# Softmax denominators of six of sixteen attention heads made directly on ScalarE

**Profile.** How to read it: one execution, slowest core, us unless ns; L and a number is a source line. 1 busy time by engine, 2 the same in 40 slices (tenths; PEclk the granted TensorE clock), 3 DMA queues, 4 the chain that set the end, 5 groups by cost and what they waited for, 6 DMA issues and landing times.

```text
span 438.7 us, 7113 instructions; the slowest of 8 cores (435.0 to 438.7 us)
## 1 busy us (share of the span) xinstructions
PE 423.2 (96%) x2711; PEld 274.1 (62%) x2711; DVE 372.5 (85%) x641; ACT 264.7 (60%) x420; POOL 69.0 (16%) x78
## 2 busy tenths in 40 slices
PE   7989899999999999999999999999999899998996
PEld 7879874445545545454554554555545488988896
DVE  4796989899888998687898998888989796989694
ACT  1846459599888778585866857868577013333300
POOL 2063150200000500000000200000500002635250
PEclk9999999999999999999999999999999999999899
DMA  5950011021130220301303023032011200000011
GB/s 153 274 188 2 1 38 63 0 96 44 55 96 5 94 93 5 99 30 68 94 3 96 4 96 97 0 96 90 9 49 31 67 2 0 1 2 0 1 49 48
DMA packets 9265, 24.58 MB, mean 56 GB/s; under 512 B 2320, under 2 KB 3088, under 8 KB 9232
## 3 DMA queue, kind: packets, MB, share of 16 engines
q1 hardware_dynamic: 9088, 24.13, 17.1%
q10 hardware_dynamic: 144, 0.01, 0.0%
HBM read 22.95 MB, written 1.18 MB: 55 GB/s over the span
## 4 chain that ended last, share of the span: by engine, by line
PE 82%; DVE 9%; issue 2%; ACT 1%; DVEq 0%
PE ps L1489 49%; PE ps L1497 13%; PE ps L1620 7%; PE ps L1604 3%; PE ps L1583 3%; DVE tiles L723 3%; PE ps L1385 2%; PE ps L1361 1%; DVE x_all L749 1%; PE ps L1417 1%; DVE stats L547 1%; PE ps L1399 1%; PE ps L1510 0%; PE ps L1459 0%; ACT h_t L1042 0%
## 5 line engine op out<-in xcount | busy, mean ns | idle before, releaser
L1489 PE MATMUL ps<-tiles,v 128*128 128x512 f32 x512 | 229.4, 596 | 0.0
L723 DVE SCALAR_TENSOR_TENSOR tiles<-r_row,batch_cols,mask_gt 128x1024 f32<-128x1024 f32 x127 | 159.6, 1285 | 26.1 <-PE ps L1489 26.1
L1489 PEld LDWEIGHTS ps<-tiles,v 128*128 128x128 f32 x512 | 93.8, 190 | 105.3 <-issue 102.2
L1216 ACT ACTIVATE sign<-r_row,batch_cols 128x1024 bf16<-128x1024 f32 x128 | 136.4, 1140 | 30.2 <-PE ps L1604 28.6
L1497 PE MATMUL ps<-v,tiles 128*128 128x129 f32 x768 | 91.6, 277 | 1.9 <-DVE tiles L723 1.6
L1497 PEld LDWEIGHTS ps<-v,tiles 128*128 128x128 f32 x768 | 88.1, 192 | 4.4 <-issue 3.4
L436 POOL TENSOR_TENSOR rstd<-var_eps,minus_half 128x8 f32<-128x8 f32 x8 | 17.2, 2150 | 196.1 <-DVE var_eps L558 174.4
L1224 ACT ACTIVATE z<-ps 128x1024 f32<-128x1024 f32 x15 | 15.4, 1025 | 35.6 <-issue 24.1
L1204 ACT ACTIVATE v<-h,batch_cols 128x128 f32<-128x128 f32 x120 | 36.7, 392 | 0.0
L1620 PEld LDWEIGHTS ps<-w_heads,work_t 128*128 128x128 f32 x256 | 30.8, 192 | 9.5 <-issue 9.5
L723 DVE SCALAR_TENSOR_TENSOR tiles<-r_row,q,mask_gt 128x1024 f32<-128x1024 f32 x28 | 35.8, 1305 | 0.4
(11 more groups left out here) (167 smaller groups left out, 346.4 us busy)
## 6 DMA issues: line engine op xcount, KB each, us to landing
scale_row<-scales_d SPq DMA_DIRECT2D x16, 512.0 KB, 4.1
r_row<-row_exps_d SPq DMA_DIRECT2D x15, 512.0 KB, 4.9
tiles<-adj_t_in SPq DMA_DIRECT2D x7, 512.0 KB, 10.9
scales_d<-scale_t SPq DMA_DIRECT2D x64, 1.0 KB
out<-x_all SPq DMA_DIRECT2D x4, 256.0 KB, 2.0
x_all<-x_in SPq DMA_DIRECT2D x2, 256.0 KB, 4.5
work_t<-adj_t_in SPq DMA_DIRECT2D x1, 512.0 KB, 4.7
x_all<-x_in SPq DMA_DIRECT2D x1, 512.0 KB, 9.6
```

What stands on the lines that cost most here:

```text
L723: nc.vector.scalar_tensor_tensor(tiles[:, k, :], r_row[:, m % ROWS, :], q_j, mask[:, k, :], ALU.max, ALU.mult).then_inc(tile_ready, 1)
L1216: nc.scalar.activation(sign[:, k, :], r_row[:, m % ROWS, :], ACT.Sign, bias=batch_cols[:, b, MINUS_Q, k, hd:hd + 1]).then_inc(sign_ready, 1)
L1489: last = nc.tensor.matmul(acc_t(m, half), v[:, m % 2, k, 0:D], tiles[:, k, half * HALF:(half + 1) * HALF], start=(k == 0), stop=(k == T - 1))
```

**Timings so far.**

| | before |
|---|---|
| time, median of 3 runs | 439.02 us (438.72 to 440.08) |
| the profiled execution's own time | 440.54 us |
| its span | 438.7 us |
| TensorE (PE) busy in it | 423.2 us, 96% |
| VectorE (DVE) busy | 372.5 us, 85% |
| ScalarE (ACT) busy | 264.7 us, 60% |
| chain of work that ended last | PE 82%, DVE 9%, issue 2%, ACT 1% |
| cores | spans 435.0 to 438.7 us, granted clock 0.994 to 1.000 |

**Reference program.**

```python
s1 = jnp.einsum('hbnd,hd->hbn', hW, a1)
s2 = jnp.einsum('hbnd,hd->hbn', hW, a2)
e = s1[..., :, None] + s2[..., None, :]
e = jax.nn.leaky_relu(e, ALPHA)            # ALPHA = 0.2
e = jax.nn.softmax(e, axis=-1)             # over all 1024 sources, not masked
att = jnp.where(adj > 0, e, jnp.float32(NEG_BIG))
out_h = jax.nn.sigmoid(jnp.einsum('hbnm,hbmd->hbnd', att, hW))
out = jnp.einsum('hbnd,h->bnd', out_h, avg_w[0]) + avg_b[0]
```

**Patch.** Heads 5, 7, 9, 11, 13 and 15 (of 0 to 15) are "direct". They have no signs, no sign sums on TensorE and no combining of sums on VectorE. In their place a DRAM row with one score for each source is spread over the partitions, and for each of eight blocks of 128 targets ScalarE makes a leaky relu of row plus target score (`leaky_row`) and then the exponential of it, whose sum over the 1024 sources is written out by the same call (`sum_exps`). The steps of a direct head stand on ScalarE in three blocks: three at the end of the head ahead of it, two at its start, and three after the tanh. The scaling of a direct head's values moves from ScalarE (eight small instructions) to VectorE (one). The squares of the mask, formerly one in each of eight heads, now stand in heads 1 to 4. The transposed rows of scores have twice the width.

```diff
@@ -86,6 +86,28 @@
 FIRST_SCALE_AT = 3
 ROWS = 3
+
+DIRECT = tuple(FIRST_HEAD + i for i in (5, 7, 9, 11, 13, 15))
+SIGN_HEADS = HEAD_MAPS - len(DIRECT)
+
+DEN_BLOCKS = {False: (0, 0, 3), True: (3, 5, T)}
+
+DEN_ROW_AFTER = {4: 1, 6: 2, 8: 3, 10: 4, 12: 5}
+
+SQUARES_AT = {1: (0, 2), 2: (2, 3), 3: (3, 6), 4: (6, 8)}
+
+def is_direct(m):
+    return m in DIRECT
+
+def sign_index(m):
+
+    return m - FIRST_HEAD - sum(d < m for d in DIRECT)
 
 def is_head(m):
...
@@ -211,7 +233,12 @@
         scale, scale_t = sb("scale", [P, SQ]), sb("scale_t", [P, SQ])
         scale_row = sb("scale_row", [P, 2, N])
 
-        row_exps_d = nc.dram_tensor("row_exps_d", (B, H, N), FP32, kind="Internal").ap()
+
+        row_bias, den_bias = sb("row_bias", [P, B, T, H]), sb("den_bias", [P, B, T, H])
+        leaky_pair = work[:].rearrange("p t d -> p (t d)"), sb("leaky", [P, N])[:]
+        dens_direct = sb("dens_direct", [P, 2, T])
+
+        row_exps_d = nc.dram_tensor("row_exps_d", (B, 2, H, N), FP32, kind="Internal").ap()
         scales_d = nc.dram_tensor("scales_d", (B * H, T, P), FP32, kind="Internal").ap()
 
         ps = ctx.enter_context(nc.psum_tensor("ps", [P, 8, HALF], FP32))
...
@@ -350,7 +379,11 @@
         def wait_row_free(eng, m):
 
             wait_for(eng, tile_ready, T * (m - ROWS + 1))
-            wait_for(eng, sign_ready, T * min(m - FIRST_HEAD - ROWS + 1, HEAD_MAPS))
+            wait_for(eng, sign_ready, T * sign_index(min(m - ROWS, LAST_HEAD) + 1))
+
+        def den_row(d):
+
+            return h_t[:, 0 if d in (0, 2) else 1]
 
         def empty(m):
             return empty_ne if masked_layer(m) == 3 else empty_gt
...
@@ -385,14 +418,23 @@
             sp.dma_start(avg_b[:], avg_b_h).then_inc(heads_loaded, 16)
             def store_row_exps(b):
                 sp.wait_ge(row_exps_ready, b + 1)
-                sp.dma_start(row_exps_d[b].rearrange("h (t p) -> (h t) p", p=P), head_rows[:]).then_inc(row_exps_out, 16)
+                sp.dma_start(row_exps_d[b].rearrange("c h (t p) -> (c h t) p", p=P), head_rows[:]).then_inc(row_exps_out, 16)
                 sp.wait_ge(row_exps_out, 16 * (b + 1))
 
             def spread_row(m):
 
                 b, hd = batch_of(m), head_of(m)
                 wait_row_free(sp, m)
-                sp.dma_start(r_row[:, m % ROWS, :], row_exps_d[b, hd:hd + 1].to_broadcast([P, N])).then_inc(row_in[m % ROWS], 16)
+                sp.dma_start(r_row[:, m % ROWS, :], row_exps_d[b, 0, hd:hd + 1].to_broadcast([P, N])).then_inc(row_in[m % ROWS], 16)
+
+            def spread_den_row(d):
+
+                b, hd = batch_of(DIRECT[d]), head_of(DIRECT[d])
+                if d < 2:
+                    sp.wait_ge(cols_done, d + 1)
+                else:
+                    sp.wait_ge(direct_den, T * (d - 1 if d in (2, 3) else d))
+                sp.dma_start(den_row(d), row_exps_d[b, 1, hd:hd + 1].to_broadcast([P, N])).then_inc(den_row_in[d % 2], 16)
 
             def spread_scale(m):
 
...
@@ -409,12 +451,15 @@
             store_row_exps(0)
             spread_row(FIRST_HEAD + 1)
             spread_row(FIRST_HEAD + 2)
+            spread_den_row(0)
             for m in range(FIRST_HEAD, LAST_HEAD + 1):
                 spread_scale(m)
                 if m == FIRST_HEAD + 5:
                     store_row_exps(1)
                 if m + 3 <= LAST_HEAD:
                     spread_row(m + 3)
+                if m - FIRST_HEAD in DEN_ROW_AFTER:
+                    spread_den_row(DEN_ROW_AFTER[m - FIRST_HEAD])
             for m in (MAPS - 2, MAPS - 1):
                 b = batch_of(m)
                 for half in range(2):
...
@@ -767,21 +812,33 @@
             def head_scale(m):
 
                 i, b, hd = m - FIRST_HEAD, batch_of(m), head_of(m)
-                dve.wait_ge(sign_used, T * (i + 1))
+                si = sign_index(m)
+                if is_direct(m):
+                    d = DIRECT.index(m)
+                    dve.wait_ge(direct_den, T * (d + 1))
+                    nc.vector.tensor_scalar(minus_den[:], dens_direct[:, d % 2], -2.0, None, ALU.mult).then_inc(head_den, 1)
+                    scale_from_den(m)
+                    return
+                dve.wait_ge(sign_used, T * (si + 1))
                 if hd == 0:
                     nc.vector.tensor_reduce(totals[:].rearrange("p h c -> p (h c)"),
                                             totals_ps.rearrange("p (t w) -> p t w", w=3), AX_X, ALU.add)
 
                 nc.vector.transpose(sums_turned[:].rearrange("p t s -> p (t s)"), sums_ps).then_inc(sums_read, 1)
-                dve.wait_ge(sums_read, i + 1)
+                dve.wait_ge(sums_read, si + 1)
                 nc.vector.tensor_reduce(sums[:], sums_turned[:, :, 0:6].rearrange("p t (c w) -> p t c w", w=3), AX_X,
                                         ALU.add).then_inc(sums_added, 1)
-                dve.wait_ge(sums_added, i + 1)
+                dve.wait_ge(sums_added, si + 1)
                 nc.vector.scalar_tensor_tensor(high[:], sums[:, :, 0], totals[:, hd, 0:1], batch_cols[:, b, R, :, hd],
                                                ALU.add, ALU.mult).then_inc(high_ready, 1)
-                dve.wait_ge(high_ready, i + 1)
+                dve.wait_ge(high_ready, si + 1)
                 nc.vector.scalar_tensor_tensor(minus_den[:], sums[:, :, 1], totals[:, hd, 1:2], high[:],
                                                ALU.subtract, ALU.subtract).then_inc(head_den, 1)
+                scale_from_den(m)
+
+            def scale_from_den(m):
+
+                i = m - FIRST_HEAD
                 dve.wait_ge(head_den, i + 1)
 
                 if i == 0:
...
@@ -790,6 +847,15 @@
                 dve.wait_ge(head_recip, i + 1)
                 wait_for(dve, scale_out, 16 * QUADS * i)
                 nc.vector.transpose(scale_t[:], scale[:]).then_inc(scale_ready, 1)
+
+            def direct_values(m):
+
+                b, hd = batch_of(m), head_of(m)
+                dve.wait_ge(exps_ready, b + 1)
+                dve.wait_ge(h_ready, b + 1)
+                dve.wait_ge(tile_used, T * (m - 1))
+                nc.vector.tensor_tensor(v[:, m % 2, :, 0:D], h[:, b], batch_cols[:, b, U, :, hd].unsqueeze(2).to_broadcast([P, T, D]),
+                                        ALU.mult).then_inc(direct_v_ready, 1)
 
             def head_work(m):
 
...
@@ -873,6 +939,11 @@
                 dve.wait_ge(half_args, b + 1)
                 nc.vector.tensor_scalar(args[:, 0], args[:, 0], SHIFT, None, ALU.add)
                 nc.vector.tensor_scalar(args[:, 1:3], args[:, 1:3], -SHIFT, None, ALU.add).then_inc(head_args, 1)
+                dve.wait_ge(head_args, b + 1)
+                wait_for(dve, rows_done, b)
+                nc.vector.tensor_copy(head_r[:, 1].rearrange("p h t -> p t h"), args[:, 0])
+                nc.vector.tensor_scalar(row_bias[:, b], tops[:], T_MAX, -SHIFT, ALU.min, ALU.add)
+                nc.vector.tensor_scalar(den_bias[:, b], tops[:], T_MAX, -SLOPE, ALU.min, ALU.mult).then_inc(den_args, 1)
 
             def make_selects():
 
...
@@ -961,6 +1032,8 @@
                         exponents(2)
                     if k == 1 and m - 3 >= FIRST_HEAD:
                         weigh(m - 3)
+                    if k == T - 1 and is_direct(m + 1):
+                        direct_values(m + 1)
                     if k == WORK_AT and m > FIRST_HEAD + 1:
                         head_work(m - 2)
                     if k == (FIRST_SCALE_AT if m == FIRST_HEAD + 1 else SCALE_AT) and m > FIRST_HEAD:
...
@@ -1212,9 +1285,36 @@
                     if hd == 0:
                         act.wait_ge(weights_split, b + 1)
 
-                wait_for(act, sign_used, T * (i - 1) + k + 1)
+                wait_for(act, sign_used, T * (sign_index(m) - 1) + k + 1)
                 nc.scalar.activation(sign[:, k, :], r_row[:, m % ROWS, :], ACT.Sign,
                                      bias=batch_cols[:, b, MINUS_Q, k, hd:hd + 1]).then_inc(sign_ready, 1)
+
+            def leaky_row(m, it):
+
+                b, hd, d = batch_of(m), head_of(m), DIRECT.index(m)
+                if it == 0:
+                    act.wait_ge(den_row_in[d % 2], 16 * (d // 2 + 1))
+                    act.wait_ge(den_args, b + 1)
+                wait_for(act, direct_den, T * d + it - 1)
+                nc.scalar.activation(leaky_pair[it % 2], den_row(d), ACT.Prelu, bias=row_bias[:, b, it, hd:hd + 1],
+                                     alpha=SLOPE).then_inc(leaky_made, 1)
+
+            def sum_exps(m, it):
+
+                b, hd, d = batch_of(m), head_of(m), DIRECT.index(m)
+                if it == 0 and d >= 2:
+                    act.wait_ge(head_den, DIRECT[d - 2] - FIRST_HEAD + 1)
+                act.wait_ge(leaky_made, T * d + it + 1)
+                nc.scalar.activation(leaky_pair[it % 2], leaky_pair[it % 2], ACT.Exp, bias=den_bias[:, b, it, hd:hd + 1],
+                                     accum_out=dens_direct[:, d % 2, it:it + 1]).then_inc(direct_den, 1)
```

(56 more changed lines are left out.)

**Outcome.** Faster: a run takes 1.1% less time than it did.

| | before | after |
|---|---|---|
| time, median of 5 and of 6 runs | 439.14 us (438.72 to 440.08) | 434.45 us (433.73 to 435.71) |
| ratio | | 0.9894, 95% interval 0.9873 to 0.9916 |
| span of the profiled execution | 438.7 us | 431.9 us |
| first product of head 0 to last product of head 15, each core | 289.6 us | 284.2 us on five cores, 284.3, 284.5 and 284.8 on the others |

A forecast was written before the change was run, and what follows sets the result against it. TensorE was taken to bound the heads' stage; 439.0 - 6.3 for sign sums + 0.5 given back at the last head = 433.2 us. The stated prediction was 433.4 us, range 431.5 to 442.

The forecast's parts named there:

- The price of the sums: TensorE in the heads' stage: dropping six heads' sign sums, 1.05 us each, saves 6.3 us.
- VectorE, put at nothing on balance: VectorE in direct heads: gains value scaling, 1.23 us, loses a transpose and three small operations, about 1.1 us.
- The loss at the last head: Last head: about 0.5 us given back, as its denominators now come later than its signs did.
- The sum over sources: ScalarE's direct-head exponentials: summing and waiting for the pass before estimated at 0.3 us each, 12 us for forty.
- 94%: ScalarE between 170 and 344 us: predicted about 94% busy with the direct heads' passes and sums.
- the strongest rival: ScalarE's exponentials: sum and wait over 0.7 us each, VectorE blocks on denominators, time near 443 us; slower 0.21.

**Why the prediction was right, and where a step of it was not.**

The forecast was 433.4 us with a range of 431.5 to 442, faster; the kernel took 434.45 us where it had taken 439.14, ratio 0.9894 (0.9873 to 0.9916). The forecast's own sum, 439.0 - 6.3 + 0.5, gives 433.2; the 0.2 us more have no term.

**The main cause** is that TensorE, the bound of the heads' stage, no longer does the sign sums of six heads. With 32 products of the same shapes a head put back into the changed kernel, and nothing else, the stage from the first head's products to the last head's went from 284.2 back to 288.9 us (it was 289.6 before the change), and the kernel took 438.0 us against 439.0 for the kernel before.

**The price of the sums, 1.05 us a head and 6.3 us for six,** held for the work removed: TensorE is busy 6.5 us less in the stage, 1.09 a head. But only five heads' sums lay on the path. In the last head VectorE sets the pace: the projection made there reads `work_t`, which VectorE writes behind its other work. There the sums on TensorE fill what is otherwise a wait: with them put back the projection waited 0.23 us for `work_t`, without them 1.39 us. The last head still gained, through VectorE. From VectorE's first tile after its last wait for TensorE to the projection it was 335.77 to 347.62 us before and is 330.05 to 340.84 after, 11.85 against 10.79 us. In between VectorE works on the last head's denominators, which stand ahead of `work_t` in its order, and there the combining of the sums (a transpose, a reduce and two small operations, 343.23 to 344.47 us) gave way to a single small operation, 337.50 to 337.69 us:

```profile
337.50 0.16 DVE L819 TENSOR_SCALAR minus_den<-dens_direct 128x8 f32<-128x8 f32 x1
337.69 0.20 DVE L846 RECIPROCAL scale<-minus_den 128x8 f32<-128x8 f32 x1
337.93 0.21 DVE L849 STREAM_TRANSPOSE scale_t<-scale 128x32 f32<-128x32 f32 x1
338.14 1.23 DVE L871 TENSOR_TENSOR work_t<-ps,scale_row 128x1024 f32<-128x1024 f32 x1
339.46 1.23 DVE L874 TENSOR_TENSOR work_t<-work_t,off 128x1024 f32<-128x1024 f32 x1
```

The forecast had neither the sixth head's sums off the path nor this shorter chain. That 1.05 us gained nearly equals the 1.09 us not gained is luck.

**VectorE, put at nothing on balance,** is the step that failed. Its busy time is indeed the same (256.0 and 256.8 us in the stage), but in a shorter stage the same work leaves it less lead. Three projections of TensorE now wait for it ahead of the last head, 0.31, 0.55 and about 0.14 us, 1.0 us in all. With the direct heads' value scaling taken off VectorE again the 0.55 us vanished; the other two did not. The 0.14 us is at 308.67 us, just behind VectorE's `dmax` (308.33 to 308.61). With the sign sums put back, TensorE came to that projection 0.9 us after `dmax` was done and did not wait: here the sums had filled the time that VectorE needed. Near 150 us VectorE runs without a pause from 140.71 to 150.59 us after the change and from 142.09 to 151.64 us before, 9.88 against 9.55 us, and the three new small operations that prepare the biases, which the forecast left out, stand in it, 0.31 us. This is read from the two timelines; no run took those three out.

**The loss at the last head, 0.5 us because ScalarE's denominators come late there,** was wrong in its cause. ScalarE made the last direct sum by 336.1 us, and VectorE, still at its tiles, asked for it at 337.50. With the leaky relus and exponentials cut to an eighth of their width the stage took 284.4 to 284.9 us, no less than 284.2. This step named the wrong engine; the size of what was given back, 0.5 us forecast and 1.0 measured, was the smaller error.

**The sum over sources,** which an exponential writes out beside its values, was put at 0.3 us each, with no row behind it, and cost 0.1 to 0.2. ScalarE is 86% busy between 170 and 344 us, not 94%: more than half of the difference is the cheaper sum, and 3.1 us are the squares of the mask, which moved out of this stretch and which the forecast did not count. So the strongest rival, over 0.7 us for each sum and a time near 443 us, did not come; its 439.0 - 6.3 + 6 us is 438.7, and the rest of its 443 was not added up. The margin is not wide: with the value scaling of the direct heads back on ScalarE (2.45 us each) VectorE waited 0.54 us for the last head's sum. The forecast also took for granted that leaky relu, exponential and tanh follow each other without a reload of ScalarE's function table. The trace bears it out: ScalarE has one table load in the whole span, 1283 ns, at its start:

```profile
1.16 1.28 ACT L1115 ACT_TABLE_LOAD   x1 [1.16 <-PEq L1960]
```

An estimate from this row: ScalarE changes between leaky relu and exponential 43 times in the stage by its timeline, and a load at each would take 43 x 1.28 = 55 us, more than the 37 us for which it stands idle there (284.80 - 247.37). The Trainium skill, "ScalarE activation tables: per-element evaluation and per-set limits", section "What a function is on this engine", gives the same 1283 ns for a load between two functions of different sets and none within one. The trace agrees with the duration.

**The whole**, by rows: five heads at 1.09 us are 5.4, less 1.0 of new waits, plus 1.05 by VectorE's shorter chain in the last head, is 5.5 us; the stage shows 5.4. The kernel's time fell by 4.7 us, its interval of 3.7 to 5.6 holds both.

**What to carry to other kernels.**

Moving work off the engine that bounds a stage pays its whole time only where that engine really sets the pace at that point: read the wait just ahead of each join, head by head, since the last round of a pipeline can have another bound than the others. "No more busy time" on the second engine isn't free when the first gets faster; every added operation eats lead, and the joins with the smallest lead start to wait. And compare a stage by the first and last start of its main instructions on all cores: here that agreed to 0.6 us or better among the cores at full clock, where whole runs of one kernel differ by two.

**What the hardware showed beyond that.**

**The clock fell after a longer wait for the projection made in the last head.** With 27 of 32 sign-sum products of six heads left out of the kernel before, TensorE waited 1.92 us there; with the value scaling of the changed kernel back on ScalarE, 2.03 us. On two of eight cores in the first case and five of eight in the second the granted clock then fell from the upper level, 2.4 GHz, towards the lower one of 1.2 GHz. Windows of core 0 in the second case:

```profile
335.00:340.30 5.30, 3.35 (x8) 1.14 (x6) 4.58 (x8) 1.99 (x4) 0.00 (x0) 1.00 0.01 1
340.40:343.60 3.20, 3.20 (x17) 3.20 (x18) 1.02 (x1) 0.00 (x0) 0.00 (x0) 0.58 0.44 164
```

The granted clock is 1.00 through the wait and 0.58 in the 3.2 us after it. The longest products of the five cores took 907 to 1061 ns where most take 592, and their stage took 285.9 or 286.0 us where the undisturbed cores of the same run took 284.3; in the first case it was 288.2 against 286.5. In the kernels before and after, with waits of 1.27 and 1.39 us at the same place, no core of the profiled executions shows it. After the stage it is seen in both kernels: between 400 and 410 us core 3's granted clock was 0.87 before and 0.83 after, and core 0's 1.00. From the last product of the stage to its end core 3 took 85.4 us before and 85.3 after, core 0 83.9 in both, so part of what whole runs differ by has nothing to do with the change. What decided between the cores of one run isn't shown.

**A few small products cost far more than their share.** Five bf16 products between two runs of fp32 products took 0.32 us from start to start, thirty-two took 0.98 us, and in both cases the fp32 products behind took 0.10 us more than elsewhere. Thinning such a group out saves less than dropping it.
